# Attention after an expert mixture on one core: one maximum instruction per score pair, preparation pieces in two PSUM banks and spread over the slots, and the MLP rounds in another order

## The chip, the cores and the metric

The kernel runs on one core of a Trainium2 chip. The metric is the device time of one launch in microseconds (us); lower is better. The kernel before took 558.03 us, the median of 3 runs (555.86 to 564.77).

## What is computed

Eight sequences of 256 tokens with 128 features pass through four layers. All sizes are fixed.

```python
# x: (8, 256, 128) f32
# L0: layer norm, norm over time, scale and shift from a small network on an embedding,
#     8 experts (128 -> 512 -> 128, relu), gated by the best two of a softmax, added to x
# L1: rotation of feature pairs by two angles of the sequence
x0*ct + x1*st, -x0*st + x1*ct, x2*cp + x3*sp, -x2*sp + x3*cp
# L2: an MLP (128 -> 512 -> 128, exact gelu) with the weights of one of 8 experts per
#     sequence, residual, layer norm
# L3: pre-norm transformer block, 16 heads of 8 features, causal attention,
#     then an MLP (gelu); the block's output is weighted by a gate per sequence
x = x + gate * (block(x) - x)
```

## The kernel before

Each engine has its own program, written out by hand, and semaphores join them. The work comes in four stages.

The **mixture** runs over 4 blocks of 512 tokens and 32 pieces of hidden features. It fills TensorE until 237 us of the profile, and the change doesn't touch it.

The **MLP rounds** (layer 2 and the norm ahead of attention) take one sequence per round. In round r TensorE (`mlp_round` of the tensor block, L728ff) transposes X of sequence r (`mlp_xT`, L696), multiplies down for sequence r-2 (L713), up for r (L705), and transposes the normed rows of sequence r-5 (`att_aT`, L725). VectorE (L1426) does in this order: residual and statistics of r-2 (`mlp_res`, L1404, L1211, L1214), norm of r-3 (`mlp_norm`, L1221, L1414), statistics of r-4 (`att_stats`), norm of r-5 (`att_norm`, which writes `an`). GpSimd has the bias (L485), the inverse roots (L419, L420), the shift (L495) and, in round 3, the rotation of the last block (L455 to L461); in rounds 2 and 5 it clears the buffers of attention. Ten rounds run alone (0 to 9). Three more (10 to 12) stand inside the first sequence of attention, at slots 1, 4 and 7 (`ONWARD`).

**Attention** (`sequences`, L295) has 24 slots per sequence, three for each of the 8 pairs of heads. At the first slot of pair k TensorE writes a causal mask into the score banks of the two heads (L852, a bf16 matmul), adds the scores query by key (L860), and in between computes the transposed scores of pair k-3, with the row maximum subtracted through an extra feature (L868). VectorE takes row maxima over 128x384 of each head (L1519). After an odd pair it merges them for four heads and writes them, split in two parts, into the stack of query rows (L1525, L1528, L1529). TensorE transposes those four heads (`queries_with_max`, L906), ScalarE copies the result (L1135), and the next odd pair needs it. ScalarE takes the exponential of the transposed scores (L1129), GpSimd cuts off what lies under the diagonal (L575), and TensorE multiplies by the values (`context`, L921) at the second slot of an odd pair. The three score banks psA0, psA1 and psD1 rotate by head, so a mask waits for the maximum three heads back.

**Preparation** (`pre`) of sequence s+1 stands in the slots of sequence s, all of it in bank psD0: two products with the query, key and value weights (`qkv0`, `qkv1`, L754) with VectorE's additions behind them (L1443, L1448), the split in two parts (`high`, `key`, `query`: L1460, L1467, L1468), and four groups of transposes (`kTa`, `kTb`, `qTa`, `qTb`, L770), each copied out by ScalarE (L1090). Each piece takes the bank when the one before has been read. Suffix a is for heads 0 to 7 (pairs 0 to 3), b for the rest. For sequence 0 the pieces stand in rounds 7 to 9.

The **tail** (`ffn_round`) does the output product and the last MLP of each sequence, and stores. It begins within slots after sequence 7.

```python
PRE = [(2, "qkv0"), (5, "qkv1"), (11, "kTa"), (14, "kTb"), (17, "qTa"), (20, "qTb")]   # TensorE
PRE = [(12, "kTa"), (15, "kTb"), (18, "qTa"), (21, "qTb")]                             # ScalarE
PRE = [(4, "qkv0"), (7, "qkv1"), (8, "high"), (10, "key"), (11, "query")]              # VectorE
```

## Time and profile before

| | us |
|---|---|
| median of 3 runs | 558.03 (555.86 to 564.77) |
| the profiled execution | 558.59 |
| its span, first to last instruction | 556.8 |
| mean granted TensorE clock | 0.886 of full |
| busy: TensorE, VectorE, ScalarE, GpSimd | 453.1, 377.4, 308.2, 183.5 |

A time in the rows is in us from the start of the span. PE is TensorE, PEld its weight loads, DVE VectorE, ACT ScalarE, POOL GpSimd. "Idle before" is how long the engine stood idle ahead of an instruction, and the arrow names whose result ended it. Busy times of TensorE depend on its clock, so they are read with the granted clock beside them: 1.00 is 2.4 GHz and 0.50 is 1.2 GHz. Parts of the work at half clock look busy for twice as long.

### The profile page before, as it was taken

Reading aid. Unit: us, or ns where it says so; the run is one execution under the profiler, and the core shown is the slowest. Engines: PE = TensorE matmul, PEld = TensorE weight load, DVE = VectorE, ACT = ScalarE, POOL = GpSimd, SP = SyncE. Lnnn points to the kernel's source line nnn. Section 1 sums busy time; section 2 is a strip of 40 time slices with the busy share of each in tenths; the row PEclk is TensorE's granted clock in tenths of the full one; section 3 lists DMA queues with packets and bytes.
Section 4 is the critical chain, followed back from the end, with each engine's and each line's share of the span. In section 5 each row is a group of like instructions: output and inputs, shape, how many; then the busy total and the mean of one; then the engine's idle time right before and its main releaser. Section 6 shows DMA issues by size and latency. Waiting matters only on the chain.

```text
span 556.8 us, 8818 instructions
## 1 busy us (share of the span) xinstructions
PE 453.1 (81%) x2789; PEld 317.2 (57%) x2789; DVE 377.4 (68%) x908; ACT 308.2 (55%) x522; POOL 183.5 (33%) x272
## 2 busy tenths in 40 slices
PE   3479999999999999997755486867777777886996
PEld 3357767766776777787543243434444443444886
DVE  6699998888888878735562645466555647475773
ACT  4678778787878878854302243434343434465442
POOL 5312233612541263259631111212121212136551
PEclk9999999999999999999875677768785867699999
DMA  7603500000011000000000000000000000000001
GB/s 260 225 1 120 211 2 1 2 0 2 0 43 13 28 2 0 2 1 2 0 0 1 1 1 0 1 2 1 1 1 1 1 1 0 2 1 2 20 19 39
DMA packets 8711, 14.07 MB, mean 25 GB/s; under 512 B 929, under 2 KB 6103, under 8 KB 8671
## 3 DMA queue, kind: packets, MB, share of 16 engines
q1 hardware_dynamic: 8671, 13.57, 7.4%
q8 instruction: 21, 0.34, 0.3%
q14 instruction: 19, 0.16, 0.1%
HBM read 12.51 MB, written 1.05 MB: 24 GB/s over the span
## 4 chain that ended last, share of the span: by engine, by line
PE 54%; DVE 26%; issue 8%; ACT 6%; POOL 4%; DMA 1%; DVEq 0%; SPq 0%; POOLq 0%; ACTq 0%
PE psD L770 5%; DVE rmax L1519 4%; PE psA L860 4%; PE psA L648 4%; PE psB L648 3%; PE psB L649 3%; PE psB L650 3%; PE psA L649 3%; PE psA L650 3%; ACT wh L1090 3%; PE psC L921 2%; DVE hidl L1378 2%; PE psD L754 2%; PE psA L852 2%; PE psD L860 2%
## 5 line engine op out<-in xcount | busy, mean ns | idle before, releaser
L1129 ACT ACTIVATE wl_after<-psB 128x768 f32<-128x768 f32 x64 | 51.9, 811 | 107.0 <-PE psB L868 107.0
L1156 ACT ACTIVATE work<-psA,pcol 128x512 f32<-128x512 f32 x128 | 88.0, 688 | 35.3 <-PE psA L650 30.9
L1378 DVE TENSOR_TENSOR hidl<-work,hidh 128x512 fp32r<-128x512 f32 x128 | 91.6, 724 | 23.2 <-ACT hidh L1160 19.1
L575 POOL TENSOR_SCALAR_AFFINE_SELECT wl_after<-wl_after 128x512 f32<-128x512 f32 x64 | 41.2, 643 | 153.7 <-ACT wl_after L1129 153.7
L1519 DVE TENSOR_REDUCE rmax<-psA 128x3 f32<-128x384 f32 x86 | 45.7, 553 | 62.7 <-PE psA L860 41.3
L445 POOL TENSOR_TENSOR ysum<-ysum,work 128x512 f32<-128x512 f32 x24 | 36.2, 1508 | 96.7 <-DVE work L1387 96.6
L1160 ACT ACTIVATE hidh<-work 128x512 fp32r<-128x512 f32 x96 | 60.7, 632 | 3.1
L648 PE MATMUL psA<-hh,wh 128*128 128x512 f32 (+1 forms) x128 | 55.8, 436 | 0.0
L648 PE MATMUL psB<-hidh,wh 128*128 128x512 f32 x128 | 51.9, 406 | 4.0 <-DVE hidl L1378 3.8
L649 PE MATMUL psA<-hl,wh 128*128 128x512 f32 (+1 forms) x128 | 51.2, 400 | 0.0
L650 PE MATMUL psA<-hh,wl 128*128 128x512 f32 (+1 forms) x128 | 51.1, 399 | 0.0
L649 PE MATMUL psB<-hidl,wh 128*128 128x512 f32 x128 | 50.7, 396 | 0.0
L650 PE MATMUL psB<-hidh,wl 128*128 128x512 f32 x128 | 50.5, 394 | 0.0
L770 PE MATMUL psD<-ident,wh 128*128 128x128 f32 x112 | 26.7, 384 | 26.5 <-ACT wh L1090 13.9
L1519 DVE TENSOR_REDUCE rmax<-psD 128x3 f32<-128x384 f32 x42 | 23.2, 553 | 28.9 <-PE psA L860 21.0
L860 PE MATMUL psA<-wh 24*128 24x256 f32 x172 | 39.8, 393 | 1.7 <-ACT qmT L1135 1.7
L868 PE MATMUL psB<-qmT,wh 26*128 26x256 f32 x256 | 39.1, 390 | 0.3 <-ACT wl_after L1129 0.3
L770 PEld LDWEIGHTS psD<-ident,wh 128*128 128x128 f32 x112 | 17.2, 190 | 35.9 <-issue 18.0
L921 PE MATMUL psC<-wl_after 128*32 128x128 f32 (+1 forms) x512 | 36.2, 415 | 0.0
L1377 DVE CAST hidh<-work 128x512 fp32r<-128x512 f32 x32 | 31.9, 997 | 1.0 <-DVE probs L1272 0.4
L860 PEld LDWEIGHTS psA<-wh 24*128 24x128 f32 x172 | 24.3, 232 | 14.4 <-issue 10.3
L648 PEld LDWEIGHTS psB<-hidh,wh 128*128 128x128 f32 x128 | 24.0, 188 | 12.9 <-DVE hidl L1378 7.2
(271 smaller groups left out, 963.9 us busy)
## 6 DMA issues: line engine op xcount, KB each, us to landing
raw<-in_moe_w SPq DMA_DIRECT2D x8, 512.0 KB, 7.8
raw<-in_mlp_w SPq DMA_DIRECT2D x8, 512.0 KB, 6.1
X<-in_x SPq DMA_DIRECT2D x4, 256.0 KB, 9.7
out<-X SPq DMA_DIRECT2D x8, 128.0 KB, 1.8
nwork<-in_mlp_rows SPq DMA_DIRECT2D x4, 192.0 KB, 3.3
wffn<-in_att_w SPq DMA_DIRECT2D x1, 512.0 KB, 6.9
mrow<-in_mlp_rows SPq DMA_DIRECT2D x2, 192.0 KB, 5.4
cond_sb<-in_cond_w SPq DMA_DIRECT2D x1, 324.0 KB, 3.2
```

The costliest lines, as they stand in the source:

```text
L575: g_.affine_select(out=diag, in_=diag, compare_op=ALU.is_ge, fill=0.0, base=0, pattern=[[0, 2], [0, 2], [1, P]], channel_multiplier=-1).th ...
L648: mm(out_ap, wh[:, wcols[0], wcols[1]:wcols[1] + P], h_hi, start=start, stop=False)
L649: mm(out_ap, wh[:, wcols[0], wcols[1]:wcols[1] + P], h_lo, start=False, stop=False)
L650: return mm(out_ap, wl[:, wcols[0], wcols[1]:wcols[1] + P], h_hi, start=False, stop=stop)
L770: last = tr(bank[:, k * T + j * P:k * T + (j + 1) * P], src.rearrange("p h c -> p (h c)"), ident[:, :])
L860: return mm(score_bank(s, h)[:, c0:c0 + 2 * P], qT[s % 2][rows_, gr, q0:q0 + P], kT[s % 2][rows_, gr, :], start=False, stop=half == 1, ski ...
L921: last = mm(out_ap, vm[s % 3][:, half, GROUP * gr + r, :], pr[:, P:3 * P] if half == 0 else pr[:, 0:P], start=half == 0 and a == 0, stop=h ...
L1129: a_(prob[:, k % 4], psB[:, :, P:4 * P], ACT.Exp, scale=scale).then_inc(prob_ready, 1)
L1156: a_(hid[:, n % 4, :], psA[:, n % 2, :], ACT.Relu, bias=col("b1", n)).then_inc(hid_ready, 1)
L1160: a_(hidh[:, n % 4, :], hid[:, n % 4, :], ACT.Copy).then_inc(hid_high, 1)
L1378: v_.tensor_tensor(hidl[:, n % 4, :], hid[:, n % 4, :], hidh[:, n % 4, :].bitcast(F32), ALU.subtract)\
L1519: v_.tensor_reduce(rmax[:, h, :], score_bank(s, h)[:, 0:3 * P].rearrange("p (b q) -> p b q", b=3), AX_X, ALU.max).then_inc(max_ready, 1)
```

## The change

1. **Maxima**: one VectorE instruction takes the row maxima of both heads of a pair over psA0 and psA1 (output 128x6 from 128x768). The score banks are these two for every pair, and both masks of pair k wait until the maximum of pair k-1 is done. A pair signals once, after both heads.
2. **Preparation**: the slots are one list for all engines (`EARLY` for sequence s+1, `LATE` for sequence s itself). `qkv0`, `qkv1` and `kTa` use psD0; `qTa`, `kTb` and `qTb` use psD1, which scores no longer need. `kTb` and `qTb` stand in slots 5 and 11 of the sequence that uses them; pair 0 waits for the a pieces and pair 4 for the b pieces.
3. **MLP rounds**: the attention norm of r-4 comes first on VectorE, then the norm of r-3, residual and statistics of r-2, statistics of r-3. The whole is one round shorter, so two rounds stand inside attention, at slots 1 and 4. GpSimd's rotation of the last block is spread over rounds 3 and 4, its clearing over rounds 6 and 7. The first sequence's pieces stand in rounds 5 to 8, in psC0.

```diff
@@ -84,14 +84,16 @@
...
-MLP_OUT, MLP_NORM, MLP_STATS, ATT_NORM = 2, 3, 4, 5
+MLP_OUT, MLP_NORM, ATT_NORM = 2, 3, 4
...
-ONWARD = (1, 4, 7)
-FIRST_AT = [(7, ["qkv0"]), (8, ["qkv1"]), (9, ["kTa", "kTb", "qTa", "qTb"])]
+ONWARD = (1, 4)
+FIRST_AT = {"qkv0": 5, "qkv1": 6, "high": 6, "key": 6, "query": 7, "kTa": 7, "qTa": 8}
+EARLY = [(2, "qkv0"), (8, "qkv1"), (11, "high"), (14, "key"), (20, "query"), (20, "kTa"), (23, "qTa")]
+LATE = [(5, "kTb"), (11, "qTb")]
...
-STEPS_OF_BLOCK = {"pool": 12, "dve": 40}
+STEPS_OF_BLOCK = {"pool": 11, "dve": 40}
@@ -283,24 +285,25 @@
...
 def aT_bank(n):
-    return psC[:, n % 2 if n < SEQS - 2 else 0, 0:T]
-def pre_bank(n):
-    return psB[:, 0, :] if n == 0 else psD[:, 0, :]
-def score_bank(s, h):
-    return (psA[:, 0, :], psA[:, 1, :], psD[:, 1, :])[(HEADS * s + h) % 3]
-def sequences(pre_at, pre, attention, onward, closing):
+    return psC[:, 1, 0:T]
+def pre_bank(n, step):
+    if n == 0 and not step.endswith("b"):
+        return psC[:, 0, :]
+    return psD[:, 0 if step in ("qkv0", "qkv1", "kTa") else 1, :]
+def sequences(steps, pre, attention, onward, closing):
...
-            for at, step in pre_at:
-                if at == slot and s < SEQS - 1:
+            for at, step in EARLY:
+                if at == slot and s < SEQS - 1 and step in steps:
...
+            for at, step in LATE:
+                if at == slot and s < SEQS and step in steps:
+                    pre(s, step)
@@ -444,21 +447,21 @@
...
+    def rotate_half(g, j):
+        s = 2 * g + j
+        xs = X[:, bass.ds(2 * s, 2), :].rearrange("p j (q c) -> p (j q) c", c=4)
+        t = rot_t[:, j].rearrange("p j (q c) -> p (j q) c", c=4)
+        cs = rot_c[:, bass.ds(s, 1), :].to_broadcast([P, 64, 4])
+        ss = rot_s[:, bass.ds(s, 1), :].to_broadcast([P, 64, 4])
+        chain.step(g_.tensor_tensor(t[:, :, 0:4:2], xs[:, :, 1:4:2], ss[:, :, 0:4:2], ALU.mult))
+        chain.link(g_.tensor_tensor(t[:, :, 1:4:2], xs[:, :, 0:4:2], ss[:, :, 1:4:2], ALU.mult))
+        chain.link(g_.tensor_tensor(xs, xs, cs, ALU.mult))
+        g_.tensor_tensor(xs, xs, t, ALU.add).then_inc(rotated, 1)
     def rotate(g):
...
-        for j in range(2):
...
-            if j == 0:
-                chain.step(g_.tensor_tensor(xs, xs, t, ALU.add))
-            else:
-                g_.tensor_tensor(xs, xs, t, ALU.add).then_inc(rotated, 1)
+        rotate_half(g, 0)
+        rotate_half(g, 1)
@@ -502,7 +505,7 @@
     def mlp_round(r):
...
-        for lag, step in ((MLP_OUT, mlp_rstd), (MLP_NORM, mlp_beta), (MLP_STATS, att_rstd)):
+        for lag, step in ((MLP_NORM, mlp_beta), (MLP_OUT, mlp_rstd), (MLP_NORM, att_rstd)):
@@ -561,12 +564,13 @@
...
-        if r == 3:
-            rotate(BLOCKS - 1)
-        if r == 5:
+        if r in (3, 4):
+            pool.wait_ge(x1_ready, BLOCKS)
+            rotate_half(BLOCKS - 1, r - 3)
+        if r == 6:
...
-            clear_values(1)
-            clear_values(2)
+        if r in (6, 7):
+            clear_values(r - 5)
...
     def mask_probs(s, k):
@@ -683,7 +687,7 @@
...
     def mlp_xT(n):
-        pe.wait_ge(rotated, n // 2 + 1)
+        pe.wait_ge(rotated, n + 1)
@@ -717,8 +721,6 @@
     def att_aT(n):
...
-            pe.wait_ge(gb_ready, E * BLOCKS)
-        if n == 1:
@@ -738,30 +740,37 @@
...
     def pre(n, step):
...
-        bank = pre_bank(n)
+        bank = pre_bank(n, step)
...
-                need(pe, qT_ready, 2 * n)
+                need(pe, kT_ready, 2 * n - 1)
...
-                    pe.wait_ge(mres, 6)
+                    pe.wait_ge(gb_ready, E * BLOCKS)
...
-                    pe.wait_ge(mres, SEQS)
+                    pe.wait_ge(mres, SEQS - 1)
...
-            if half == 1:
-                pe.wait_ge(kT_ready if qk_ else qT_ready, 2 * n + 1)
-            elif qk_:
+            if step == "kTa":
...
+            elif step == "qTa":
+                pe.wait_ge(stack_ready, 2 * n + 2)
+                if n == 0:
+                    pe.wait_ge(kT_ready, 1)
+                else:
+                    pe.wait_ge(qT_ready, 2 * n)
+            elif step == "kTb":
+                pe.wait_ge(qT_ready, 2 * n + 1)
+                if n == 0:
+                    pe.wait_ge(mres, SEQS - 1)
...
-                pe.wait_ge(stack_ready, 2 * n + 2)
@@ -844,20 +853,20 @@
...
-    def score_mask(s, h):
-        need(pe, max_ready, HEADS * s + h - 2)
-        if s == 0 and h < 3:
+    def score_masks(s, k):
+        need(pe, max_ready, PAIRS * s + k)
+        if (s, k) == (0, 0):
...
-        mm(score_bank(s, h)[:, P:3 * P], ident16[:, :], mask_qk[:, :], start=True, stop=False,
-           skip_group_check=True)
-    def score_half(s, h, half):
-        gr, r = divmod(h, GROUP)
+        for i in range(2):
+            mm(psA[:, i, P:3 * P], ident16[:, :], mask_qk[:, :], start=True, stop=False, skip_group_check=True)
+    def score_half(s, k, i, half):
+        gr, r = divmod(2 * k + i, GROUP)
...
-        return mm(score_bank(s, h)[:, c0:c0 + 2 * P], qT[s % 2][rows_, gr, q0:q0 + P], kT[s % 2][rows_, gr, :],
+        return mm(psA[:, i, c0:c0 + 2 * P], qT[s % 2][rows_, gr, q0:q0 + P], kT[s % 2][rows_, gr, :],
...
     def score_t_half(s, k, i, half):
@@ -872,25 +881,23 @@
...
-            if k == 0:
-                pe.wait_ge(qT_ready, 2 * (s + 1))
-            for i in range(2):
-                score_mask(s, 2 * k + i)
+            score_masks(s, k)
+            if k in (0, PAIRS // 2):
+                pe.wait_ge(kT_ready, 2 * s + 1 + k // 4)
+                pe.wait_ge(qT_ready, 2 * s + 1 + k // 4)
...
-            if (so, ko) == (0, 0):
-                pe.wait_ge(qT_ready, 2)
...
-                    fresh = score_half(s, 2 * k + i, half)
-                    if half == 1:
-                        fresh.then_inc(s_ps, 1)
+                    fresh = score_half(s, k, i, half)
...
+        if new:
+            fresh.then_inc(s_ps, 1)
@@ -900,7 +907,7 @@
...
-            pe.wait_ge(aT_ready, SEQS - 2)
+            pe.wait_ge(aT_ready, SEQS)
@@ -1424,8 +1427,7 @@
...
     def mlp_round(r):
-        for lag, step in ((MLP_OUT, mlp_res), (MLP_NORM, mlp_norm), (MLP_STATS, att_stats),
-                          (ATT_NORM, att_norm)):
+        for lag, step in ((ATT_NORM, att_norm), (MLP_NORM, mlp_norm), (MLP_OUT, mlp_res), (MLP_NORM, att_stats)):
@@ -1514,13 +1516,13 @@
     def attention(s, k, part_):
...
-        for h in (2 * k, 2 * k + 1):
-            dve.wait_ge(s_ps, HEADS * s + h + 1)
-            v_.tensor_reduce(rmax[:, h, :], score_bank(s, h)[:, 0:3 * P].rearrange("p (b q) -> p b q", b=3),
-                             AX_X, ALU.max).then_inc(max_ready, 1)
+        dve.wait_ge(s_ps, PAIRS * s + k + 1)
+        v_.tensor_reduce(rmax[:, 2 * k:2 * k + 2, :],
+                         psA[:, :, 0:3 * P].rearrange("p i (b q) -> p i b q", b=3), AX_X, ALU.max)\
+            .then_inc(max_ready, 1)
...
-            dve.wait_ge(max_ready, HEADS * s + 2 * k + 2)
+            dve.wait_ge(max_ready, PAIRS * s + k + 1)
```

The order on VectorE within a sequence that prepares the next one, before:

```order
L1443 TENSOR_TENSOR qk<-psD,arow 128x256
L1448 TENSOR_TENSOR wl_after<-psD,arow 128x2x4x8 x2
L1519 TENSOR_REDUCE rmax<-psA 128x3
L1519 TENSOR_REDUCE rmax<-psD 128x3
L1443 TENSOR_TENSOR qk<-psD,arow 128x256
L1448 TENSOR_TENSOR wl_after<-psD,arow 128x2x4x8 x2
L1460 CAST wh<-qk 128x64x8
L1519 TENSOR_REDUCE rmax<-psA 128x3 x2
L1525 TENSOR_TENSOR rmax<-rmax 128x4
L1528 CAST wh<-rmax 128x2x4
L1529 TENSOR_TENSOR wh<-rmax,wh 128x2x4
L1467 TENSOR_TENSOR wh<-qk,wh 128x2x16x8
```

and in the changed kernel, with pair 0's maximum in the first row:

```order
L1520 TENSOR_REDUCE rmax<-psA 128x6
L1445 TENSOR_TENSOR qk<-psD,arow 128x256
L1450 TENSOR_TENSOR wl_after<-psD,arow 128x2x4x8 x2
L1520 TENSOR_REDUCE rmax<-psA 128x6
L1527 TENSOR_TENSOR rmax<-rmax 128x4
L1530 CAST wh<-rmax 128x2x4
L1531 TENSOR_TENSOR wh<-rmax,wh 128x2x4
L1520 TENSOR_REDUCE rmax<-psA 128x6
L1445 TENSOR_TENSOR qk<-psD,arow 128x256
L1450 TENSOR_TENSOR wl_after<-psD,arow 128x2x4x8 x2
```

The two additions behind `qkv0` and `qkv1` stood one pair apart and stand two pairs apart now.

TensorE at the end of a pair, before; the L770 rows are `kTa`, in slot 11, and `kTb`, in slot 14, with one pair between them:

```order
L921 MATMUL psC<-wl_after 32x256 x4
L921 MATMUL psC<-wl_after 32x128 x4
L770 MATMUL psD<-ident,wh 128x128 x4
L852 MATMUL psA<-mask_qk,ident 128x256 x2
L860 MATMUL psA<-wh 128x256 x2
L868 MATMUL psB<-qmT,wh 128x256 x2
L860 MATMUL psA<-wh 128x256 x2
L868 MATMUL psB<-qmT,wh 128x256 x2
L906 MATMUL psC<-ident,wh 128x128 x2
L770 MATMUL psD<-ident,wh 128x128 x4
```

and in the changed kernel, `kTa` in slot 20, pair 7, and `qTa` in slot 23, right ahead of the next sequence's pair 0 in the last row:

```order
L913 MATMUL psC<-ident,wh 128x128 x2
L779 MATMUL psD<-ident,wh 128x128 x4
L862 MATMUL psA<-mask_qk,ident 128x256 x2
L869 MATMUL psA<-wh 128x256 x2
L877 MATMUL psB<-qmT,wh 128x256 x2
L869 MATMUL psA<-wh 128x256 x2
L877 MATMUL psB<-qmT,wh 128x256 x2
L928 MATMUL psC<-wl_after 32x256 x4
L928 MATMUL psC<-wl_after 32x128 x4
L779 MATMUL psD<-ident,wh 128x128 x4
L862 MATMUL psA<-mask_qk,ident 128x256 x2
```

Such a neighbourhood of two groups occurs once per sequence instead of three times, and its two groups have banks of their own.

VectorE in one MLP round, before:

```order
L1404 TENSOR_TENSOR X<-psB,X 128x256
L1211 BN_STATS st_m<-X 128x6 x2
L1214 BN_AGGR mv_m<-st_m 128x2 x2
L1221 TENSOR_SCALAR X<-X,mv_m,rs_m 128x128 x2
L1414 TENSOR_TENSOR X<-X,hh_after 128x256
L1211 BN_STATS st_a<-X 128x6 x2
L1214 BN_AGGR mv_a<-st_a 128x2 x2
L1221 TENSOR_SCALAR an<-X,mv_a,rs_a 128x128 x2
```

and in the changed kernel:

```order
L1224 TENSOR_SCALAR an<-X,mv_a,rs_a 128x128 x2
L1224 TENSOR_SCALAR X<-X,mv_m,rs_m 128x128 x2
L1417 TENSOR_TENSOR X<-X,hh_after 128x256
L1407 TENSOR_TENSOR X<-psB,X 128x256
L1214 BN_STATS st_m<-X 128x6 x2
L1217 BN_AGGR mv_m<-st_m 128x2 x2
L1214 BN_STATS st_a<-X 128x6 x2
L1217 BN_AGGR mv_a<-st_a 128x2 x2
```

The norm that writes `an`, for which TensorE's transposes wait, went from the end of the round to its start.

## Rows read from the trace of the kernel before

**Rows 1.** The page: 40 equal slices of the span, in tenths.
```profile
PE   3479999999999999997755486867777777886996
PEclk9999999999999999999875677768785867699999
```
**Rows 2.** Windows: stretch, us, busy of PE, PEld, DVE, ACT, POOL (instructions), clock, DMA, GB/s.
```profile
240.93:299.63 58.70, 41.58 (x232) 35.50 (x232) 28.48 (x108) 18.40 (x43) 33.35 (x64) 0.83 0.00 1
299.63:332.92 33.29, 19.90 (x133) 11.51 (x132) 17.52 (x55) 9.92 (x16) 6.01 (x10) 0.63 0.00 1
332.92:486.62 153.70, 116.45 (x1033) 65.86 (x1033) 86.12 (x236) 60.66 (x102) 30.69 (x48) 0.74 0.00 1
486.62:499.80 13.18, 10.73 (x139) 5.97 (x142) 9.65 (x25) 7.64 (x12) 4.48 (x7) 0.94 0.00 1
499.80:556.80 57.00, 46.50 (x350) 39.37 (x350) 35.17 (x93) 25.47 (x55) 26.95 (x44) 1.00 0.07 20
```
**Rows 3.** Waits of TensorE, 240.93 to 299.63: total us, times, longest.
```profile
PE psC L725 <- DVE an L1221: 14.2, 5, 3.5
```
**Rows 4.** Waits of TensorE, 332.92 to 486.62 (sequences 1 to 6).
```profile
PE psD L770 <- ACT wh L1090: 12.0, 14, 1.1
PE psD L754 <- DVE wl_after L1448: 11.6, 6, 1.9
PE psD L770 <- DVE wh L1468: 9.7, 6, 2.0
```
**Rows 5.** Timeline, sequence 7 at full clock: start us, us, instruction, idle before.
```profile
489.20 1.02 DVE L1519 TENSOR_REDUCE rmax<-psA 128x3 f32<-128x384 f32 x2 [0.73 <-PE psA L860]
489.90 0.28 PE L852 MATMUL psD<-mask_qk,ident 128*128 128x256 bf16 x1
...
490.15 0.64 POOL L575 TENSOR_SCALAR_AFFINE_SELECT wl_after<-wl_after 128x512 f32<-128x512 f32 x1 [1.11 <-ACT wl_after L1129]
...
490.23 0.38 PE L860 MATMUL psA<-wh 24*128 24x256 f32 x1
...
490.25 0.55 DVE L1525 TENSOR_TENSOR rmax<-rmax 128x4 f32<-128x4 f32 x1
...
491.28 0.44 PE L906 MATMUL psC<-ident,wh 128*128 128x128 f32 x2 [0.55 <-DVE wh L1529]
...
491.76 0.38 ACT L1135 ACTIVATE qmT<-psC 128x256 fp32r<-128x256 f32 x1
...
492.20 0.38 PE L860 MATMUL psA<-wh 24*128 24x256 f32 x1 [0.17 <-ACT qmT L1135]
...
492.63 0.86 PE L921 MATMUL psC<-wl_after 128*32 128x256 f32 x16
...
492.73 0.56 DVE L1519 TENSOR_REDUCE rmax<-psA 128x3 f32<-128x384 f32 x1 [0.58 <-PE psD L860]
```
**Rows 6.** Timeline and window, sequence 4: TensorE idle ahead of `qkv1`.
```profile
414.43 0.35 DVE L1448 TENSOR_TENSOR wl_after<-psD,arow 128x64 f32<-128x64 f32 x2
...
414.83 0.91 PE L754 MATMUL psD<-watt,hidh_after 128*128 128x384 f32 x2 [1.95 <-DVE wl_after L1448]
...
413.00:415.00 2.00, 0.17 (x1) 0.17 (x2) 1.68 (x7) 0.02 (x1) 0.64 (x1) 1.00 0.00 0
```
**Rows 7.** Timeline, one pair at half clock.
```profile
406.69 0.42 PE L852 MATMUL psD<-mask_qk,ident 128*128 128x256 bf16 x1
...
407.25 0.58 PE L860 MATMUL psD<-wh 24*128 24x256 f32 x1
...
408.08 0.56 DVE L1519 TENSOR_REDUCE rmax<-psD 128x3 f32<-128x384 f32 x1 [2.55 <-PE psD L860]
```
**Rows 8.** Timeline: pieces of preparation at full clock.
```profile
277.46 0.81 PE L754 MATMUL psB<-watt,hidh_after 128*128 128x384 f32 x2
...
329.83 0.66 PE L770 MATMUL psD<-ident,wh 128*128 128x128 f32 x4 [1.08 <-ACT wh L1090]
...
331.96 0.59 ACT L1090 ACTIVATE wh<-psD 128x512 fp32r<-128x512 f32 x1
```
**Rows 9.** The chain that ended last: one of the tail's alternating pairs of steps.
```profile
543.14 1.99 PE psA L820 x8
545.13 1.80 PE psB L828 x16
```

More of the change, by code:

```diff
@@ L587, in closing @@
                     ffn_round(0)
-            sequences([], None, attention, mlp_round, closing)
+            sequences((), None, attention, mlp_round, closing)
             for r in range(1, SEQS + 1):
@@ L988, in _ @@
                     sum_T(BLOCKS - 1)
-                for at, steps in FIRST_AT:
-                    if at == r:
-                        for step in steps:
-                            pre(0, step)
+                for step in ("qkv0", "qkv1", "kTa", "qTa"):
+                    if FIRST_AT[step] == r:
+                        pre(0, step)
             pe.wait_ge(const_ready, 4)
@@ L1001, in closing @@
                     ctx_out(0)
-            PRE = [(2, "qkv0"), (5, "qkv1"), (11, "kTa"), (14, "kTb"), (17, "qTa"), (20, "qTb")]
-            sequences(PRE, pre, attention, mlp_round, closing)
+            sequences(("qkv0", "qkv1", "kTa", "qTa", "kTb", "qTb"), pre, attention, mlp_round, closing)
             for r in range(1, SEQS + 3):
@@ L1188, in _ @@
                 mlp_round(r)
-                for at, steps in FIRST_AT:
-                    if at == r:
-                        for step in steps:
-                            pre(0, step)
+                for step in ("kTa", "qTa"):
+                    if FIRST_AT[step] == r:
+                        pre(0, step)
             def closing(slot):
@@ L1196, in closing @@
                     ctx_T(0)
-            PRE = [(12, "kTa"), (15, "kTb"), (18, "qTa"), (21, "qTb")]
-            sequences(PRE, pre, attention, mlp_round, closing)
+            sequences(("kTa", "qTa", "kTb", "qTb"), pre, attention, mlp_round, closing)
             for r in range(1, SEQS + 2):
@@ L1441, in pre @@
                     need(dve, pv_ps, 4 * (n - 2))
-                    ps = pre_bank(n)
+                    ps = pre_bank(n, step)
                     chain.step(v_.tensor_tensor(qk[:, 1 - j].rearrange("p q h d -> p (q h d)"), ps[:, 0:2 * D],
@@ L1569, in _ @@
                     add_sum(BLOCKS - 1)
-                for at, steps in FIRST_AT:
-                    if at == r:
-                        for step in steps:
-                            if step in ("qkv0", "qkv1"):
-                                pre(0, step)
-                        if "qkv1" in steps:
-                            for step in ("high", "key", "query"):
-                                pre(0, step)
+                for step in ("qkv0", "qkv1", "high", "key", "query"):
+                    if FIRST_AT[step] == r:
+                        pre(0, step)
             def closing(slot):
@@ L1583, in closing @@
                     ctx_x4(0)
-            PRE = [(4, "qkv0"), (7, "qkv1"), (8, "high"), (10, "key"), (11, "query")]
-            sequences(PRE, pre, attention, mlp_round, closing)
+            sequences(("qkv0", "qkv1", "high", "key", "query"), pre, attention, mlp_round, closing)
             for r in range(1, SEQS + 3):
```

18 lines of the change are left out of this document (5 added, 13 removed).

## The prediction

> **What bounds the kernel now.** I read the slices of the page first [rows 1]: TensorE is full up to about slice 18, and from there its clock falls to between 0.5 and 0.8 and stays so until slice 36. The mixture ahead of it isn't touched, so I leave it out. The windows divide the rest into five stretches [rows 2]: the rounds up to the first score (58.70 us), sequence 0 (33.29), sequences 1 to 6 (153.70, or 25.6 each), sequence 7 up to its last maximum (13.18) and the tail (57.00). Sequence 7 has nothing to prepare and takes half as long as its neighbours. So preparation costs some 12 us per sequence.
>
> TensorE looks busy for 116.45 us of the 153.70, but at a granted clock of 0.74 [rows 2]: 116.45 x 0.74 / 6 = 14.4 us of work per sequence at full clock. The other engines carry less or the same: VectorE 86.12 / 6 = 14.4, ScalarE 10.1, GpSimd 5.1. No engine is a bound at 25.6. What stands between is latency and clock. The waits of TensorE name it [rows 4]: 12.0 us for ScalarE's copies between the groups of transposes, 11.6 for VectorE's additions ahead of `qkv1`, 9.7 for the split ahead of `kTa`; together 33.3 us, 5.5 per sequence. All three come from one bank handed from piece to piece. At 412 to 415 `qkv1` waits behind the maxima, the merge and the addition of `qkv0`, and TensorE does 0.17 us of work in 2 us [rows 6]. Half clock follows such holes.
>
> **Sequences 1 to 6.** The pieces are moved, not removed: seven of TensorE and five of VectorE per sequence, in the same number and size. I lay the new order of slots out with durations of sequence 7, where the clock is full.
>
> The new loop first. Both score banks are held until the pair's maximum is done. Two heads now take 1.02 us in two instructions that overlap, 0.56 for one alone [rows 5]. One instruction over twice the elements is not in the trace. At most it takes 1.02. The second of the two added 0.46, so a start without elements is some 0.10, and at least 0.92 remains; I take 0.95. Then 0.05 to the mask, 0.33 from mask to scores (489.90 to 490.23) and 0.53 from scores to the maximum (492.20 to 492.73) [rows 5]. Sum 1.86 us per pair, 14.9 per sequence.
>
> On top of that comes what is later than the masks. After an odd pair the merge holds VectorE until about 2.05 us after the maximum began (489.20, merge from 490.25, the transposes it releases at 491.28) [rows 5], 0.19 beyond the loop. That shows after pairs 1 and 5: 0.4. After pairs 3 and 7 a group of transposes stands behind `context`, and the next pair needs its copy. From scores to scores that is 0.43 for the pair's own matmuls (492.20 to 492.63), 0.80 for `context` [rows 5], 0.66 for the group, 0.59 for the copy [rows 8] and 0.1 of signals: 2.58, or 0.72 beyond the loop, twice: 1.4. ScalarE copies the context of the sequence before just ahead of one of them, for about as long as another such copy; 0.2 more. The remaining pieces fall into slack: `qkv0` (0.81) [rows 8] and the queries' transposes run while VectorE reduces. Sum 14.9 + 0.4 + 1.4 + 0.2 = 16.9 us. That stands above the 14.4 of either engine. I allow 0.6 for collisions that this plan doesn't see: 17.5 per sequence, so 6 x 17.5 = 105 against 153.7, a gain of 48.7. The floor is 16.9, a gain of 52. The other end keeps today's clock: 14.4 / 0.74 = 19.5 of TensorE and 2.5 us of waits, 22 per sequence, a gain of 22.
>
> Why I take the full clock: sequence 7 holds 0.94 over a stretch that begins at half clock, while TensorE is busy for 10.73 of 13.18 us [rows 2]. My plan has no hole over 0.7 us, and the hole in [rows 6] is 1.95.
>
> The merge's first instruction works on 4 elements a row and takes 0.55 us; it ends when GpSimd's cut ends (490.15 + 0.64 = 490.79 against 490.80) [rows 5]. The Trainium skill explains this on the page SBUF — State Buffer (SBUF: two separate sides): VectorE with two SBUF inputs and GpSimd lock a shared pair of ports, and the one that starts first keeps it for its whole instruction. By that rule, with which the trace agrees, a maximum that ends a little earlier than 490.15 would let the merge go first, and the 0.4 above would go: 2.4 us over six sequences, inside the allowance. By the row alone the merge stays as late as it is.
>
> **Sequence 7** loses. It had three banks and the merge loop from maximum to maximum over two pairs, 492.73 - 489.20 = 3.53 us [rows 5]. With two banks it is max(1.86, 2.05) + 1.86 = 3.9, and it now holds its own `kTb` and `qTb`, with the 0.72 behind pair 3. 13.18 becomes about 15.3: a loss of 2.1, between 1.2 (the merge goes first) and 7 (half clock).
>
> **The rounds.** TensorE waits 14.2 us in 5 waits for the attention norm, up to 3.5 us each [rows 3], because that norm is VectorE's last step and waits itself for residual, norm and statistics of three other sequences in the same round. First in the round, its input is a round old. The new order leaves a different loop: statistics, inverse root on GpSimd, norm. GpSimd is busy 33.35 us of the 58.70, TensorE 41.58 x 0.83 = 34.5 at full clock [rows 2]; neither lets the stretch go under 34.5. `kTb` and `qTb` leave for the slots, and the other pieces no longer stand in a row in front of the first score; of the 14.2 I keep a third as waits on GpSimd, which got no work less. The gain is 9.5 of waits and 6.5 for the pieces and the clock, 16: 58.7 becomes 42.7. Ends: 6 (the waits move to `mres` and the rotation, each round keeps its length and only the pieces go) and 20.
>
> **Sequence 0** exceeds the later ones by 33.29 - 25.6 = 7.7 us, for the three rounds inside it. Two are left, without the norm's wait: 4.5 on 17.5, so 22 instead of 33.3, a gain of 11.3. Ends: 5 and 14.
>
> **The tail** has clock 1.00 and unchanged work: nothing, between -1 and +1.
>
> **Sum.** The profiled execution took 558.59, its span 556.8 and 1.8 around it, 0.6 over the median of 558.03. 558.6 - 48.7 + 2.1 - 16 - 11.3 = 484.7; I say 485.
>
> **Rivals.**
> *The clock keeps its pattern.* The holes shrink, but many small ones remain: up to 0.7 us twice a sequence, and waits on GpSimd in the rounds. Then the six sequences gain 22, the rounds 8, sequence 0 8, and sequence 7 loses 3: 558.6 - 35 = 524. For it: 0.74 over 153.7 us although TensorE looks busy for three quarters of it [rows 2]. Against it: sequence 7.
>
> *The waits only move.* A piece that I placed in slack isn't: the loop over two banks runs through VectorE's queue, where the additions behind `qkv0` stand between two maxima. If each of seven pieces adds 0.6 us of VectorE to the loop and half the clock's gain is lost, a sequence takes 23.5, and the six gain 13. With 6 for the rounds, 5 for sequence 0 and 3 lost in sequence 7 that is 558.6 - 21 = 538.
>
> *Slower: TensorE stays at half clock to the end.* One mechanism: every pair now ends in a wait for its maximum, so TensorE is never continuously busy, and from the first score on the chip grants 0.50. At half clock the loop is 0.95 + 0.05 + 0.56 + 0.83 = 2.4 [rows 7], which doesn't decide; TensorE's own work does, 2 x 14.4 = 28.8 per sequence. The six take 173 (+19), sequence 7 takes 24 (+11), the tail, whose chain alternates 1.99 and 1.80 [rows 9] some seven times, at least 27 more, and rounds and sequence 0 give back 15: 558.6 + 42 = 601. It decides once more than about a third of the attention stretch's gain goes to clock. Against it: pair for pair sequence 7 waits in the same way at full clock. The Trainium skill (TensorE: Matmul & The Clock Gate, What's actually happening) says that the low clock is the default and that activity releases it. By that rule frequent small waits are no harm as long as the engine counts as active, and a reader who trusted it alone would drop this rival; I keep it small.
>
> **How the numbers follow.** Forecast 0.68; clock pattern 0.18; waits only move 0.10 (half of it within 2%, about what a measurement of this kernel can tell from no change); half clock to the end 0.04. The floor terms give 558.6 - 52 + 1.2 - 20 - 14 = 474, and a loop where neither merge nor allowance costs anything gives a few less: the low end is 470. The high end takes in the first rival: 525. Faster by over 2%: 0.68 + 0.18 + 0.05 = 0.91; within: 0.05; slower: 0.04.
>
> **What would show it.** First score near 284 instead of 299.6; sequence to sequence 17 to 18 us; clock over 0.9 from sequence 1 on; the waits of L770's and L754's successors on TensorE near nothing, and in their place short waits of the mask for the maximum; the maximum at 0.95 us; sequence 7 longer than 13.2. It would be wrong if windows of 0.5 clock remain without holes over 1 us in front of them, if the new maximum took over 1.1 us, or if TensorE waited in the rounds for `mres` as long as it did for `an`.

## The result, and the profile after

The changed kernel takes 487.32 us (median of 4 runs, 483.82 to 495.74); the kernel before, run beside it, 559.25. The ratio is 0.871, 95% interval [0.860, 0.882]: faster by 13%, where 485 was predicted. The profiled execution took 483.82 us, its span is 482.1; it is the fastest of the four, with a mean granted clock of 0.979, and the slowest has 0.945. The slices of the page, to be read beside [rows 1]:

```profile
PE   2379999999999999999997757888988888778996
...
PEclk9999999999999999999999966999999998999999
```

The long stretch between 0.5 and 0.8 that began at slice 19 is gone; two slices at 0.6 are left, from 277 to 301 us, in the last rounds and in sequence 0 with its two rounds. The five windows (columns as in [rows 2]; rounds, sequence 0, sequences 1 to 6, sequence 7, tail):

```profile
241.12:285.75 44.63, 36.38 (x230) 31.57 (x230) 31.47 (x111) 17.55 (x42) 32.27 (x62) 0.92 0.00 1
285.75:308.98 23.23, 15.95 (x131) 9.32 (x128) 17.36 (x46) 9.64 (x15) 6.98 (x12) 0.78 0.00 1
308.98:410.46 101.48, 88.61 (x1033) 50.68 (x1033) 89.39 (x186) 62.76 (x102) 33.54 (x48) 0.98 0.01 2
410.46:425.07 14.61, 11.22 (x146) 6.33 (x150) 9.41 (x16) 8.49 (x14) 4.48 (x7) 1.00 0.01 2
425.07:482.10 57.03, 46.50 (x350) 39.37 (x350) 35.15 (x92) 25.48 (x55) 26.97 (x44) 1.00 0.07 20
```

I counted more sharply from the first maximum of one sequence to that of the next. In that count the 74.7 us between the two spans divide as follows:

| Stretch | before | after | gain | predicted |
|---|---|---|---|---|
| rounds up to the first maximum | 59.5 | 45.2 | 14.4 | 16 |
| sequence 0 | 33.0 | 23.2 | 9.8 | 11.3 |
| sequences 1 to 6 | 154.0 | 101.5 | 52.5 | 48.7 |
| sequence 7 | 12.3 | 14.1 | -1.7 | -2.1 |
| tail and head | | | -0.2 | 0 |

A sequence takes 16.75 us; only the sixth takes 17.7. TensorE's waits over sequences 1 to 6 (engine, line, what it waited for: total us, times, longest), for [rows 4]:

```profile
PE psA L869 <- issue: 6.7, 13, 0.5
PE psA L862 <- DVE rmax L1520: 4.1, 6, 0.7
PE psC L913 <- DVE wh L1531: 1.0, 5, 0.2
```

None of the three waits of [rows 4] is among them. The mask L862 waits for the maximum at times, and L869, the first score of a pair, stands behind the copy that the plan had put there. (The profile names no releaser for L869; the time does, see 350.20 and 350.89 below.) The timeline of sequence 3 shows both kinds of step, first pair 1 to 2, then pair 3 to 4 (start us, us, instruction, idle before):

```profile
344.91 0.96 DVE L1520 TENSOR_REDUCE rmax<-psA 128x6 f32<-128x768 f32 x1 [0.17 <-PE psA L869]
...
345.59 0.66 PE L779 MATMUL psD<-ident,wh 128*128 128x128 f32 x4
...
345.83 0.64 POOL L579 TENSOR_SCALAR_AFFINE_SELECT wl_after<-wl_after 128x512 f32<-128x512 f32 x1 [1.24 <-ACT wl_after L1134]
345.90 0.58 DVE L1527 TENSOR_TENSOR rmax<-rmax 128x4 f32<-128x4 f32 x1
...
346.62 0.28 PE L869 MATMUL psA<-wh 24*128 24x256 f32 x2
...
346.94 0.96 DVE L1520 TENSOR_REDUCE rmax<-psA 128x6 f32<-128x768 f32 x1
...
348.82 0.96 DVE L1520 TENSOR_REDUCE rmax<-psA 128x6 f32<-128x768 f32 x1
...
349.50 0.66 PE L779 MATMUL psD<-ident,wh 128*128 128x128 f32 x4
...
350.20 0.60 ACT L1095 ACTIVATE wh<-psD 128x512 fp32r<-128x512 f32 x1
...
350.89 0.39 PE L869 MATMUL psA<-wh 24*128 24x256 f32 x2 [0.52 <-issue]
...
351.43 0.96 DVE L1520 TENSOR_REDUCE rmax<-psA 128x6 f32<-128x768 f32 x1 [0.26 <-PE psA L869]
```

From 344.91 to 346.94 are 2.03 us, with the merge L1527 between the maxima, and on TensorE the group `kTb` (345.59) ahead of the next scores (346.62). From 348.82 to 351.43 are 2.61: the scores of pair 4 start at 350.89, when the copy begun at 350.20 is done. In the rounds, TensorE's longest waits over 241.12 to 285.75, for [rows 3]:

```profile
PE psC L727 <- DVE an L1224: 4.0, 1, 4.0
PE psD L700 <- DVE X L1407: 1.7, 1, 1.7
PE psB L700 <- DVE X L1407: 1.5, 1, 1.5
```

### The profile page after: what moved, and what is told of

It reads as the page before. It is cut to its first block, busy times and chain, and to the rows that moved or that the text cites. A ratio compares the mean times of both kernels' runs of the same rounds, so it can differ in the third digit from the quotient of the medians.

```text
span 482.1 us, 8763 instructions
## 1 busy us (share of the span) xinstructions
PE 416.6 (86%) x2789; PEld 296.5 (62%) x2789; DVE 383.2 (79%) x844; ACT 310.0 (64%) x522; POOL 186.2 (39%) x272
## 4 chain that ended last, share of the span: by engine, by line
PE 52%; DVE 29%; issue 8%; POOL 5%; ACT 3%; DMA 1%; SPq 0%; DVEq 0%; POOLq 0%; ACTq 0%
DVE rmax L1520 5%; PE psA L652 4%; PE psA L869 4%; PE psB L652 4%; PE psB L653 4%; PE psB L654 4%; PE psA L653 4%; PE psA L654 4%; PE psC L928 3%; PE psA L862 3%; DVE hidl L1381 3%; PE psD L779 3%; PE psD L756 2%; PE psC L913 2%; DVE rmax L1527 2%
## 5 line engine op out<-in xcount | busy, mean ns | idle before, releaser
L1381 DVE TENSOR_TENSOR hidl<-work,hidh 128x512 fp32r<-128x512 f32 x128 | 91.6, 725 | 23.2 <-ACT hidh L1165 19.3
L579 POOL TENSOR_SCALAR_AFFINE_SELECT wl_after<-wl_after 128x512 f32<-128x512 f32 x64 | 44.0, 688 | 94.7 <-ACT wl_after L1134 94.7
L1520 DVE TENSOR_REDUCE rmax<-psA 128x6 f32<-128x768 f32 x64 | 61.2, 957 | 16.1 <-PE psA L869 15.3
L869 PE MATMUL psA<-wh 24*128 24x256 f32 x256 | 33.0, 334 | 7.2 <-issue 7.2
L862 PE MATMUL psA<-mask_qk,ident 128*128 128x256 bf16 x128 | 25.6, 282 | 9.6 <-DVE rmax L1520 8.2
L869 PEld LDWEIGHTS psA<-wh 24*128 24x128 f32 x256 | 20.0, 188 | 21.9 <-issue 15.8
L877 PE MATMUL psB<-qmT,wh 26*128 26x256 f32 x256 | 32.4, 330 | 0.3 <-ACT wl_after L1134 0.2
L652 PEld LDWEIGHTS psA<-hh,wh 128*128 128x128 f32 x128 | 24.4, 191 | 11.1 <-ACT work L1161 6.6
L928 PE MATMUL psC<-wl_after 128*32 128x128 f32 (+1 forms) x512 | 28.1, 338 | 0.5
L654 PEld LDWEIGHTS psA<-hh,wl 128*128 128x128 f32 x128 | 24.5, 191 | 6.1
```

The source lines that it names most:

```text
L579: g_.affine_select(out=diag, in_=diag, compare_op=ALU.is_ge, fill=0.0, base=0, pattern=[[0, 2], [0, 2], [1, P]], channel_multiplier=-1).th ...
L652: mm(out_ap, wh[:, wcols[0], wcols[1]:wcols[1] + P], h_hi, start=start, stop=False)
L654: return mm(out_ap, wl[:, wcols[0], wcols[1]:wcols[1] + P], h_hi, start=False, stop=stop)
L862: mm(psA[:, i, P:3 * P], ident16[:, :], mask_qk[:, :], start=True, stop=False, skip_group_check=True)
L869: return mm(psA[:, i, c0:c0 + 2 * P], qT[s % 2][rows_, gr, q0:q0 + P], kT[s % 2][rows_, gr, :], start=False, stop=half == 1, skip_group_ch ...
L928: last = mm(out_ap, vm[s % 3][:, half, GROUP * gr + r, :], pr[:, P:3 * P] if half == 0 else pr[:, 0:P], start=half == 0 and a == 0, stop=h ...
```

## The experiments

Twelve runs followed: ten more kernels, one of them twice, and the changed kernel once more. Ratios are to the kernel before, run beside each. All edits are on the changed kernel unless another is named.

**Slots or banks?** The first kernel keeps the change's two score banks, its single maximum and its rounds, and puts the preparation back into the old slots and into one bank:

```diff
-            return psD[:, 0 if step in ("qkv0", "qkv1", "kTa") else 1, :]
+            return psD[:, 1 if n == 0 else 0, :]
-EARLY = [(2, "qkv0"), (8, "qkv1"), (11, "high"), (14, "key"), (20, "query"), (20, "kTa"), (23, "qTa")]
-LATE = [(5, "kTb"), (11, "qTb")]
+EARLY = {"pe": [(2, "qkv0"), (5, "qkv1"), (11, "kTa"), (14, "kTb"), (17, "qTa"), (20, "qTb")], ...
```

> The changed kernel, but sequences 1 to 7 are prepared in the slots of before (TensorE 2, 5, 11, 14, 17, 20) and in one bank, psD0; the two score banks, the single maximum per pair and the new rounds stay. Theory (the gain in attention comes from where the pieces stand and from their banks, and half clock follows the holes): a sequence takes about 25 us again, the granted clock there is 0.7 to 0.8, and the time is 487 + 6 x 8 = 535 us. Rival (the gain comes from one maximum instead of two and from a mask that waits for the pair): a sequence stays under 18 us and the time under 500.

550.13 us, ratio 0.984 [0.975, 0.993], 15 us above what was expected. Its runs spread from 540.05 to 556.84 us, the longer ones at a lower clock, and the profiled one is the fastest. In it the sequences are back at 25.0 us. Its window over sequences 1 to 6 and TensorE's waits in it:

```profile
317.84:468.10 150.26, 111.52 (x1032) 62.59 (x1032) 83.67 (x187) 60.73 (x102) 30.59 (x48) 0.77 0.00 1
```
```profile
PE psD L781 <- ACT wh L1097: 11.5, 13, 1.1
PE psD L759 <- DVE wl_after L1452: 11.5, 6, 1.9
PE psD L781 <- DVE wh L1472: 9.6, 6, 1.9
```

These are the three waits of [rows 4] again, to within 0.5 us each. Two of them are for the bank to be read out; the third, behind L1472, is for data, the split that `kTa` transposes. The counterpart has the new slots, but the old three rotating score banks, a maximum for each head, and all pieces but those of the first sequence in one bank:

```diff
-            return psD[:, 0 if step in ("qkv0", "qkv1", "kTa") else 1, :]
+            return psD[:, 0, :]
+        def score_bank(s, h):
+            return (psA[:, 0, :], psA[:, 1, :], psD[:, 1, :])[(HEADS * s + h) % 3]
```

> The changed kernel with the three rotating score banks and one maximum per head of before, and therefore all pieces of preparation in psD0, at the wide slots of the change. Theory (two banks cost a loop of 1.86 to 2.05 us per pair where three allow 1.77; wide slots do the work, the second bank for the pieces isn't needed): 0 to 1.5 us less per sequence, 476 to 487. Rival (the second bank is what removes the waits): the waits between pieces come back, a sequence takes 19 us or more, and the time is over 500.

489.3 us, 0.872 [0.867, 0.878], the time of the changed kernel, where 476 to 487 was expected; TensorE waits for no piece. So with wide spacing one bank is enough for the gain of sequences 1 to 6, and the second preparation bank and the joint maximum change nothing measurable in the kernel's time. The profile is finer: an undisturbed sequence, one at clock 1.00 throughout, takes 16.16 us here, 0.6 less than in the changed kernel, but three of the six take 17.4 to 17.6, at clock 0.90. The fourth combination, tight slots with two preparation banks, was not run, so it is not shown that the second bank would have failed without the spacing. The maximum by itself, again as one instruction for each head:

> The changed kernel with two maximum instructions per pair, one per head and bank, and the signal behind the second. Theory (my step: 1.02 us for two against 0.95 for one, and the loop over two banks runs through it): 0.07 us for each of 64 pairs, up to 4.5 us, time 488 to 492. Rival (the merge or TensorE's work sets the pair, the maximum has slack): less than 1 us.

491.83 us, 0.874 [0.866, 0.882] against 0.871 [0.860, 0.882]: no difference that can be told by the kernel's time. One of its maxima takes 0.548 us (median of 128), the joint one 0.958. An undisturbed sequence takes 16.99 us against 16.75, so the joint maximum is worth about a quarter of a microsecond per sequence.

**Clock or handover?** Tight slots cost 25.0 - 16.75 = 8.3 us a sequence, by the waits of a piece for the one before it (handovers) and by a lower clock at once. To part them, I gave TensorE useless matmuls in the kernel with tight slots, ahead of the waits of each piece:

```diff
+                if n >= 2 and step != "qkv0":
+                    for _ in range(6):
+                        mm(psD[:, 1, 0:2 * P], ident16[:, :], mask_qk[:, :], start=True, stop=True)
```

> This is the tight preparation of e1_tight (550.13 us, 25.05 us for a sequence, TensorE clock 0.77 over sequences 1 to 6) with 30 added matmuls of 256 columns in each of sequences 1 to 6, six ahead of each of the waits of the preparation pieces; their results are read by nobody. They are about 0.11 us each at the full clock, 3.3 us a sequence. Theory (most of what the tight slots cost is the lower clock that the waits bring on, and the waits themselves are the smaller part): with the gaps filled the clock stays near 1.0 and a sequence takes 19 to 22 us, so the kernel 515 to 532 us in spite of 180 more matmuls. Rival (the waits alone make the 8 us of a sequence, the clock only follows): the clock may rise, a sequence stays at 25 us or grows, 545 to 560 us.

523.99 us, 0.935 [0.931, 0.940]: 180 more matmuls, and 26 us less by the medians (16 between the two profiled executions). Sequences 1 to 6 now take 22.26 us each, at clock 1.00 instead of 0.77 (the added ones are the group L748):

```profile
318.34:451.87 133.53, 107.93 (x1212) 66.04 (x1212) 83.21 (x187) 60.60 (x102) 30.58 (x48) 1.00 0.01 1
```
```profile
L748 PE MATMUL psD<-mask_qk,ident 128*128 128x256 bf16 x180 | 24.7, 274 | 0.0
```

The question was then whether the added matmuls are themselves a part of the 22.26. A second filling has fewer, `range(8 if step in ("qkv1", "kTa") else 3)`:

> As e9_fill (523.99 us, 22.26 us a sequence at clock 1.00), but with 25 added matmuls a sequence instead of 30, laid where the waits were long: 8 ahead of qkv1 and of kTa, 3 ahead of kTb, qTa and qTb. In e9_fill the short waits had been 0.9 us and had 0.8 us of added matmuls, which also pushed the work behind them. Theory A (part of the 22.26 us was the added matmuls themselves, and the clock is the larger part of what tight slots cost): clock still near 1.0 and 20.5 to 21.5 us a sequence, kernel 513 to 520 us. Theory B (22.26 us is what the handovers take at the full clock, whatever is laid into them): 22 to 22.5 us a sequence, 522 to 526 us; then the clock is 2.8 us of the 8.3 and the handovers are 5.5.

524.28 us, 0.935 [0.930, 0.940], and 22.25 us a sequence, the same to 0.01. Theory B holds. The window:

```profile
318.51:452.02 133.51, 104.81 (x1182) 63.08 (x1182) 83.19 (x187) 60.61 (x102) 30.58 (x48) 1.00 0.01 1
```

So in the profiled executions the clock is 25.04 - 22.25 = 2.8 of the 8.3 us, and the handovers are 22.25 - 16.75 = 5.5. By the medians of the whole kernels the filling takes off 26 us and the wide slots another 37, so the clock's share is larger there, since the profiled execution with tight slots is the fastest of its kind, but still the smaller of the two. My theory ahead of the first filling, that the clock is the larger part, was wrong. One handover in the filled kernel shows why the clock can't mend it. VectorE's column, sequence 3:

```profile
364.76 0.96 DVE L1525 TENSOR_REDUCE rmax<-psA 128x6 f32<-128x768 f32 x1 [0.97 <-PE psA L874]
365.75 0.58 DVE L1532 TENSOR_TENSOR rmax<-rmax 128x4 f32<-128x4 f32 x1
366.37 0.18 DVE L1535 CAST wh<-rmax 128x8 fp32r<-128x8 f32 x1
366.58 0.17 DVE L1536 TENSOR_TENSOR wh<-rmax,wh 128x8 fp32r<-128x8 f32 x1
366.69 0.42 DVE L1450 TENSOR_TENSOR qk<-psD,arow 128x256 f32<-128x256 f32 x1
367.03 0.35 DVE L1455 TENSOR_TENSOR wl_after<-psD,arow 128x64 f32<-128x64 f32 x2
369.04 0.96 DVE L1525 TENSOR_REDUCE rmax<-psA 128x6 f32<-128x768 f32 x1 [1.66 <-PE psA L874]
```

`qkv1` must wait until L1450 and L1455 have emptied the bank of `qkv0`. They stand behind a maximum and its merge on VectorE, whose speed is not TensorE's clock; the next pair's scores stand behind `qkv1` on TensorE. The pair takes 4.28 us where the changed kernel takes 2.03.

**Other slots.** Pieces moved to take the copy out of the scores' way:

```diff
-EARLY = [..., (20, "query"), (20, "kTa"), (23, "qTa")]
-LATE = [(5, "kTb"), (11, "qTb")]
+EARLY = [..., (17, "query"), (17, "kTa"), (20, "qTa")]
+LATE = [(5, "kTb"), (8, "qTb")]
```

> The changed kernel with kTa in slot 17 and qTa in slot 20 (with query in 17), and qTb in slot 8, so that no pair waits for a copy of transposes that stand right ahead of it. Theory (my step: 0.72 us behind pairs 3 and 7): a sequence goes from 16.75 to about 15.4 us, the time by 7 x 1.4 = 9 to 10 us down, 478. Rival (the two-bank loop through VectorE's queue takes what the copies give): under 3 us, 485 to 487.

487.85 us, 0.873 [0.867, 0.880]: no difference. The rival held. Pair 3's maximum comes 6.18 us after the sequence's first, where it was 5.79, since `qkv1` and `qTb` now stand in a row before its mask; what pair 4 and the next sequence's first pair gain, pair 3 and pair 6 take, and an undisturbed sequence is only 0.2 shorter (16.54). The third score bank together with pieces every three slots (`qkv0` 2, `kTb` 5, `qTb` 8, `qkv1` 11, `high` and `key` 14, `query` and `kTa` 17, `qTa` 20; banks as in the counterpart above):

> Three score banks and one maximum per head as in before, one preparation bank, and slots further apart from their users: qkv0 2, kTb 5, qTb 8, qkv1 11, high and key 14, query and kTa 17, qTa 20. Theory (both stalls, the copies behind pairs 3 and 7 and the two-bank loop, are separate and add): a sequence takes 14.5 to 15.3 us, time 470 to 477. Rival (one bank for seven pieces at three slots' distance waits): 485 or more.

479.85 us, 0.850 [0.843, 0.857], and a sequence of 15.93:

```profile
313.33:408.93 95.60, 86.31 (x1032) 51.48 (x1032) 84.27 (x235) 63.09 (x103) 30.69 (x48) 1.00 0.01 2
```

Run again in one series with the changed kernel:

> The same kernel as e7_three_slots (479.85 us, ratio 0.8502), now in one series with the changed kernel. Theory (a third score bank and pieces every three slots take 0.8 us from each of seven sequences): 1 to 1.5% below the changed kernel. Rival (what was seen lay between the chips): within 0.5% of it.

> The changed kernel again, beside e10_best_again: ratio to the kernel before 0.865 to 0.878, as in its first measurement.

480.17 us, 0.855 [0.850, 0.860], against 489.25 us, 0.873 [0.869, 0.877]. The intervals are apart: 1.9% below the changed kernel, somewhat more than expected.

**The rounds.** Only the norm's place in VectorE's round, put back to the end:

```diff
-... ((ATT_NORM, att_norm), (MLP_NORM, mlp_norm), (MLP_OUT, mlp_res), (MLP_NORM, att_stats))
+... ((MLP_NORM, mlp_norm), (MLP_OUT, mlp_res), (MLP_NORM, att_stats), (ATT_NORM, att_norm))
```

> The changed kernel, but on VectorE the attention norm of an MLP round comes last in the round instead of first; lags and everything else stay. Theory (the place of that norm is what TensorE waited for): TensorE waits about 2 us more in each of six rounds, the first score comes 8 to 12 us later and the time is about 497. Rival (GpSimd's inverse roots set the round, whatever VectorE's order): the first score moves by less than 2 us, 485 to 489.

497.82 us, 0.887 [0.882, 0.892]; the first maximum comes at 291.79 instead of 286.29, and sequence 0 takes 28.49 us at clock 0.58. The time is what was expected, the way only in part: the first score moves by 5.5 us, not by 8 to 12, and another 5.3 are in sequence 0. TensorE's wait for the norm up to the first maximum is back (in the changed kernel: 4.0 in one wait):

```profile
PE psC L727 <- DVE an L1224: 12.0, 6, 3.1
```

All of the rounds as before (lags, order, rotation, three rounds within sequence 0), under the new attention:

> The changed kernel with the rounds of before: order, lags, rotation and clearing of before, three rounds inside sequence 0 and the first sequence's a pieces in rounds 7 to 9 (its b pieces stay in slots 5 and 11). Theory (my sum: the rounds gave about 14 and sequence 0 about 10): the first score comes near 296 us and sequence 0 takes about 4 us more than in the changed kernel, time 500 to 507. Rival (the rounds' gain is only the b pieces that left for the slots): the first score comes at 289 or before, time under 493.

502.5 us, 0.893 [0.886, 0.901]; first maximum at 295.59, sequence 0 28.02 at clock 0.63, later sequences 16.75 but for one of 18.91. So the rounds are worth 15 us of the 72, and the norm's place alone 10.5 of those.

**The rounds' clock.** In the fastest kernel so far sequence 0 still ran at clock 0.59, behind waits for the norm. They were filled in the same way (tile n is here the normed rows of sequence n):

```diff
             def att_aT(n):
+                need(pe, aT_ready, n)
+                for _ in range({4: 30, 6: 20, 7: 16}.get(n, 0)):
+                    mm(psC[:, 1, T:2 * T], ident16[:, :], mask_qk[:, :], start=True, stop=True)
                 pe.wait_ge(anorm, n + 1)
```

> The kernel of e7_three_slots (479.85 and 480.17 us) with added matmuls of 256 columns, whose results nobody reads, ahead of TensorE's waits for the attention norm: 30 for tile 4 (a wait of 4.0 us at 277, after which the clock fell to 0.50 from 281.8 on), 20 for tile 6 (2.75 us) and 16 for tile 7 (2.25 us). In e7_three_slots sequence 0 ran at clock 0.59 and took 24.84 us, though TensorE was busy without a hole from 299 to 309. Theory (the waits for the norm put the clock down, and a busy TensorE pays for it long after): clock over 0.9 in sequence 0, which takes 19 to 21 us, and the kernel 473 to 476 us. Rival (sequence 0 is as long as VectorE and GpSimd make it): the clock rises, sequence 0 stays over 23.5 us and the kernel at 479 to 482 us.

476.14 us, 0.847 [0.843, 0.850], against 0.855 [0.850, 0.860] without: about 4 us less, the intervals just meet. Neither expectation held whole. The clock rose to 0.81, not to 0.9, and sequence 0 took 23.38 us (24.84 and 23.59 in the two profiles without filling). Between the profiled executions the gain is 2.2 to 2.7 us, so how much of the 4 is the filling's is not settled. The window of sequence 0:

```profile
287.26:310.64 23.38, 20.78 (x170) 13.62 (x170) 16.46 (x50) 9.88 (x16) 6.45 (x11) 0.81 0.00 1
```

The timeline shows three things. Tile 4's wait was filled, and tile 5's, where I had added nothing, grew from 0.66 to 2.33 us; TensorE is at half clock from 286 to 292 behind it. In that stretch the 20 matmuls for tile 6 took 4.45 us, so that the transposes began at 291.40, though the norm had been done at 289.42: the filling itself held up tile 6 by about 2 us.

```profile
275.80 3.11 PE L729 MATMUL psC<-mask_qk,ident 128*128 128x256 bf16 x27
279.58 0.44 PE L735 MATMUL psC<-ident,an 128*128 128x128 f32 x2 [0.67 <-DVE an L1233]
...
283.87 0.60 DVE L1233 TENSOR_SCALAR an<-X,mv_a,rs_a 128x128 f32<-128x128 f32 x2 [1.59 <-POOL rs_a L426]
...
284.57 0.41 PE L735 MATMUL psC<-ident,an 128*128 128x128 f32 x2 [2.33 <-issue]
...
287.16 4.45 PE L729 MATMUL psC<-mask_qk,ident 128*128 128x256 bf16 x20
291.40 0.64 PE L735 MATMUL psC<-ident,an 128*128 128x128 f32 x2
```

And the clock doesn't set the pace of these rounds. VectorE's norm of tile 5 begins 5.36 us after that of tile 4 (278.51 to 283.87), where it is 5.37 without the filling, and waits for GpSimd's inverse root in both, 1.59 and 1.60 us. A faster TensorE only waits longer for it.

This is the fastest version of the study. A shorter chain through VectorE and GpSimd, or filling tile 5's wait and less for tile 6, was not tried.

## Why the prediction was right

**The loop.** The plan of the slots is what held, to 0.15 us of 16.9 in the sum; its terms missed by up to 0.2 and nearly cancelled. The maximum: predicted 0.95 us, measured 0.957. A plain pair: 1.86, measured 1.88. With eight pairs the loop is 15.04 instead of 14.9. A pair behind the merge: 0.19 beyond that, twice; measured 2.03 - 1.88 = 0.15 after pair 1, but 0.03 after pair 5. Even the 0.15 is not the merge's alone: the scores ahead of that maximum end only at 346.62 + 0.28 = 346.90, behind the group `kTb`, one of the pieces that the plan let fall into slack. A pair behind a copy: 2.58, measured 2.61 after pair 3 and 2.68 after pair 7. The plan had 0.2 more for the copy of the context; that copy stands in pair 3, from 349.64 to 350.24, while the group behind it ends at 350.16 by itself, so it costs next to nothing. The offsets of the eight maxima in sequence 3 are 0, 1.88, 3.91, 5.79, 8.40, 10.29, 12.20 and 14.07, and the next begins at 16.75.

The 0.6 allowed for collisions was not used, so the six sequences gained 52.5, not 48.7. Rounds and sequence 0 gained 3.1 less than forecast. That the sum of 484.7 lies within 1 us of the profiled 483.82 is therefore in part luck: a surplus of 3.8 covers these misses.

**The merge** still begins inside GpSimd's cut and ends with it (345.83 + 0.64 = 346.47, 345.90 + 0.58 = 346.48 in the timeline above), as the prediction took it by the row. Its fastest instance, of 32, takes 0.17 us. The rule of the Trainium skill that the prediction quoted (SBUF — State Buffer, SBUF: two separate sides) goes with that. The same trace shows the other direction too: GpSimd's cut, 0.64 us elsewhere, took 0.87 to 0.89 in the 13 cases where it began 0.02 to 0.05 us behind VectorE's L1469, an instruction with two inputs in SBUF; this one is in sequence 3:

```profile
356.10 0.42 DVE L1469 TENSOR_TENSOR wh<-qk,wh 128x256 fp32r<-128x256 f32 x1
356.12 0.89 POOL L579 TENSOR_SCALAR_AFFINE_SELECT wl_after<-wl_after 128x512 f32<-128x512 f32 x1 [1.25 <-ACT wl_after L1134]
```

What the prediction expected of a merge that goes first, that its cost would go, did not come. In the kernel with tight slots and in its first filling this happened once each, in sequence 0. The merge took 0.17 us there, but the cast behind it met the cut and took 0.50 and 0.53 instead of 0.18, so that the split's last step began 1.72 and 1.75 us after the start of the maximum, where it is 1.82 elsewhere (344.91 to 346.73) and most of the delay stayed:

```profile
301.58 0.17 DVE L1529 TENSOR_TENSOR rmax<-rmax 128x4 f32<-128x4 f32 x1
301.62 0.64 POOL L581 TENSOR_SCALAR_AFFINE_SELECT wl_after<-wl_after 128x512 f32<-128x512 f32 x1 [8.90 <-ACT wl_after L1136]
301.78 0.50 DVE L1532 CAST wh<-rmax 128x8 fp32r<-128x8 f32 x1
```

**The clock** came back as I took it to: 0.98 over sequences 1 to 6. The first rival had a sequence at today's clock, with most of the waits gone, at 22 us. What a run shows at 22.25 us is the opposite case, full clock with the tight handovers left. I had set the waits at 33.3 / 6 = 5.5 us per sequence [rows 4] and the fillings measured 5.5 for them; the clock's own part is 2.8. The rival "the waits only move" was right for one of the experiments (the earlier slots) and not for the change, and "half clock to the end" did not occur. One listed sign of being wrong did: a window of half clock "without holes over 1 us in front of" it, in the sixth sequence, at a price of about 1 us (the last section has it). The rule of the Trainium skill that was weighed there (TensorE: Matmul & The Clock Gate, What's actually happening), that activity releases the higher clock, agrees with the two fillings, whose added work has no other use: 0.77 became 1.00.

**The rounds** gained 14.4 of the 16, from terms of 9.5 (waits) and 6.5 (the pieces and the clock). Waits for the norm fell from 14.2 to 4.0, a little further than "of the 14.2 I keep a third". But TensorE now also waits 3.2 us, and 0.3 more in a third wait, for the residual X (L1407; the rows above), nearly as long as for the norm, which the list of what would prove me wrong had named `mres`. With the old rounds the first maximum comes 9.3 us later, so the order is worth about what the first term had. The second term was too large: the other 5.1 is not the rounds' order, and only argued to be the pieces that moved behind it.

**Sequence 0** took 23.2 where I said 22. The failed step is "two are left, without the norm's wait": both rounds inside the sequence still wait for it, 2.75 and 2.19 us, and the clock is 0.50 from 287.58 to 297.82. The sequence exceeds the later ones by 6.5 us, not by 4.5:

```profile
288.63 0.69 PE L727 MATMUL psC<-ident,an 128*128 128x128 f32 x2 [2.75 <-DVE an L1224]
293.94 0.69 PE L727 MATMUL psC<-ident,an 128*128 128x128 f32 x2 [2.19 <-DVE an L1224]
```

VectorE waits for GpSimd's inverse root (its waits over rounds and sequence 0, 241.12 to 308.98):

```profile
DVE an L1224 <- POOL rs_a L423: 7.7, 6, 1.6
```

**Sequence 7** lost 1.7 against 2.1, head and tail 0.2 against nothing.

**By the experiments**, the 72 us are two things. One is the wide spacing of the pieces, without which the kernel takes 550 (63 us by the medians, 56 by the profiled executions), the other the rounds (15 us). They overlap in sequence 0, where tight slots cost 7.9 us and the old rounds 4.8, while the change gained 9.8. Banks and the joint maximum, which I had reasoned with at length, only had to do no harm. The step that says too much is "all three come from one bank handed from piece to piece": at wide spacing one bank has none of these waits, as the counterpart with 489 us shows, and one of the three, 9.7 us, was for the split's data and not for the bank.

## What to carry to other kernels

When pieces of work are handed through one buffer between loop steps, first space them so that each consumer's queue has passed its next long instruction; a second buffer can be unnecessary (550 us with tight and 489 with wide slots, one preparation bank in both; the score banks differ too, which at wide slots made no difference of the time). Lay such a loop out from durations of a stretch that already runs clean: this gave 16.9 for 16.75, with errors of up to 0.2 in its terms. And where waits and a low clock come together, part them by filling the waits with useless work: what remains at full clock is the handover's own price. Size the filling for the clock it will run at: 20 matmuls took 4.45 us at half clock and held up what they should only bridge.
